# A fused embedding kernel: its head rebuilt, with the encodings interleaved into the turning of the weights

## The edit

- The small loads (parameters, x, scales) are issued by ScalarE; SyncE issues the eight mask and weight rows at once, with six mask buffers for three, and the parameters are turned at the third row.
- The first encoding (eight features groups of the first 256 rows) leaves the loop that masks w1, and stands in the first eight steps of the turning of w1.
- Tile 1's first block is made right after that of tile 0, into psB. All statistics and residuals of tiles 0 and 1 stand between the two turnings. Some squares of the ortho rows come later.
- The second encoding is in two stages: two slots while w2 is turned, six during tile 1's second block, which now stands in the head too. The tiles begin with tile 2.
- GpSimd's exponential of 640 columns waits for the end of tile 1's second block; the sines go ahead of it.
- The image groups are multiplied one batch later, the last three in batches 6 and 7; the loop covers batches 1 to 5.
- In text tiles the encodings of slots 0 and 1 both stand ahead of the row work.

```diff
-        MB = 3
+        MB = 6
...
         def group_of(g, j):
-            if isinstance(g, int) and g >= NB - 1:
-                return NB - 1 if (g, j) == (NB - 1, 1) else None
-            return g if j == 3 else None
+            if not isinstance(g, int):
+                return g - 1 if j == 3 else None
+            return {(NB - 2, 1): NB - 3, (NB - 2, 3): NB - 2, (NB - 1, 1): NB - 1}.get((g, j))
...
-            for j in range(TILES):
+            for j in range(2, TILES):
                 tile(0, j)
-            with eng.Fori(1, NB - 1) as g:
+            with eng.Fori(1, NB - 2) as g:
...
@block.tensor
             for r in range(KT):
...
-                if r < KT - 1:
-                    gather(0, r + 1, 0)
...
+            def next_gather(m):
+                if m < KT - 1:
+                    gather(0, m + 1, 0)
+            turn_weights(0, lambda r: w1_nat[:, r, :], lambda m: None, next_gather, encoded_product)
+            for h in range(2):
+                layer1(0, 1, 1, h, psB)
+            spread_sum(1, sq8[:, :], psT)
...
+            pe.wait_ge(w_scaled[1], 1)
+            pe.wait_ge(z_turned, 32)
+            turn_weights(1, w2_nat, before_w2, second_gather, lambda h, k: product2(h, k, (z_hi, z_lo)))
+            rest = KT - len(HEAD_SLOTS)
+            for h in range(2):
+                layer2(1, h, z_last, lambda k: gather(1, len(HEAD_SLOTS) + rest * h // 2 + k // 2, 1)
+                       if k % 2 == 0 and k // 2 < rest // 2 else None)
...
@block.vector
             for r in range(KT):
-                encode(0, r, 0, None, between_encoding(r))
+                dve.wait_ge(mask_spread, r + 1)
+                after(dve, masked, r - 1)
+                dve.tensor_scalar(bmask[:, r % 2, :], psA[:, r % 2, 0:32], 0.0, None, ALU.is_gt)\
+                    .then_inc(mask_read, 1)
+                if r < KT - 2:
+                    mask_sum(r + 2)
...
-                low(r, 0, r)
...
             def between(m):
+                if m < KT - 1:
+                    dve.wait_ge(scanned, m + 1)
+                    encode(0, m + 1, 0, None)
+                if m < KT:
+                    low(m, 0, m)
...
+            weights_low(0, w1, between)
+            flip_nibbles()
+            rows_low(0, 0, 0)
+            statistics(0, 0)
+            low_nibbles()
+            normalise(0, 0, rowcoef[:, 0:1])
+            residual(0, 0, 0)
+            residual(0, 0, 1)
+            statistics(1, 0)
+            rows_low(1, 1, 1)
+            statistics(0, 1)
+            high_nibbles()
+            normalise(1, 0, None)
+            build(0)
+            build(1)
+            normalise(0, 1, rowcoef[:, 1:2])
+            residual(1, 1, 0)
+            residual(1, 1, 1)
+            statistics(1, 1)
+            z_low(0)
+            build(2)
...
+            build(3)
+            weight_scale(1)
+            normalise(1, 1, None)
...
+            weights_low(1, w2, between_w2)
+            for d in range(len(HEAD_SLOTS), KT + 1):
+                if d < KT:
+                    dve.wait_ge(scanned, KT + d)
+                    second_encode(d)
...
@block.gpsimd
-            exp(tmp[5], tmp[3], tmp[1], tmp[2], tmp[4])
-
             tt(norm[:, :], ea, ea, ALU.mult)
...
+            pool.wait_ge(l2_done, 4)
+            exp(tmp[5], tmp[3], tmp[1], tmp[2], tmp[4])
```

More of the change, by code:

```diff
@@ L159, in fusion_kernel @@
                   .rearrange("p (a b) -> p a b", a=KT) for n in range(2)]
+        zr, zi = (zp[:, n, :, :].rearrange("p a b -> p (a b)") for n in range(2))
         NT = LOGS * H2
@@ L298, in _ @@
             load_idx(0, 1)
[L299 to L315, removed]
+            for r in range(KT):
                 load_w1(r)
@@ L347, in tile @@
                 i, q = TILES * g + j, 2 * g + j // 2
-                if not (isinstance(g, int) and g == 0 and j == 0):
+                if not (isinstance(g, int) and (g, j) == (0, 2)):
                     turn_z(i - 1, (z_hi, z_lo))
@@ L363, in tile @@
                         turn_h((j // 2 + 1) % 2, half)
+            sp.wait_ge(hot_ready, 1)
+            load_idx(1, 0)
+            turn_z(0, (z_hi, z_lo))
+            turn_z(1, z_last)
+            sp.wait_ge(hrow_ready, 2)
+            for half in range(2):
+                sp.wait_ge(lo_ready, KT + 4 * half + 4)
+                sp.sem_inc(turn_allowed, 1)
+                turn_h(1, half)
             whole(sp, tile)
@@ L401, in product1, with layer1 @@
                 wh, wl = (w[:, k, h * HD:(h + 1) * HD] for w in w1)
-                pe.matmul(psA[:, h, :], hi, wh, start=(k == 0), stop=False)
-                pe.matmul(psA[:, h, :], hi, wl, start=False, stop=False)
-                mm = pe.matmul(psA[:, h, :], lo, wh, start=False, stop=(k == KT - 1))
+                pe.matmul(bank[:, h, :], hi, wh, start=(k == 0), stop=False)
+                pe.matmul(bank[:, h, :], hi, wl, start=False, stop=False)
+                mm = pe.matmul(bank[:, h, :], lo, wh, start=False, stop=(k == KT - 1))
                 if k == KT - 1:
                     mm.then_inc(l1_done, 1)
-            def layer1(q, i, j, h):
-                after(pe, h1_ready, 2 * (i - 1) + h + 1)
+            def layer1(q, i, j, h, bank=psA):
+                if bank is psA:
+                    after(pe, h1_ready, 2 * (i - 1) + h + 1)
                 for k in range(KT):
@@ L422, in product2, with layer2 @@
                     mm.then_inc(l2_done, 1)
-            def layer2(i, h, z_cols):
+            def layer2(i, h, z_cols, between=lambda k: None):
                 after(pe, out_ready, 2 * (i - 1) + h + 1)
@@ L428, in layer2 @@
                 for k in range(KT):
+                    between(k)
                     product2(h, k, z_cols)
@@ L433, in token_group @@
                 pe.wait_ge(uy_ready, g + 1)
-                after(pe, tok_ready, 2 * g)
+                pe.wait_ge(tok_ready, 2 * g + 2)
                 for u in range(HG):
@@ L441, in token_group, with turn_weights @@
                         mm.then_inc(kmm_done, 1)
-            def turn_weights(l, nat, before, product):
+            def turn_weights(l, nat, before, behind, product):
                 for m in range(2 * KT + 3):
@@ L454, in turn_weights @@
                         mm.then_inc(w_turned[l], 1)
+                        behind(m)
                     if m >= 3:
@@ L506, in _, with encoded_product, before_w2, second_gather @@
             pe.wait_ge(centred, KT)
-            pe.wait_ge(mask_read, KT)
             pe.wait_ge(tok_taken, 3)
             pe.wait_ge(sig_read, 1)
[L510 to L521, removed]
+            def encoded_product(h, k):
+                if h == 0:
+                    pe.wait_ge(hi_ready, k + 1)
+                    pe.wait_ge(lo_ready, k + 1)
+                product1(0, h, k, psA)
+            def next_gather(m):
[5 more added lines that the diff above has]
+            spread_sum(1, sq8[:, :], psT)
+            def before_w2(m):
+                if m % KT == 0:
+                    pe.wait_ge(w2_built, 4 * (m // KT) + 4)
+                if m == 2:
+                    pe.wait_ge(h1_ready, 4)
+            def second_gather(m):
+                if m in HEAD_SLOTS:
+                    gather(1, HEAD_SLOTS.index(m), 1)
+            pe.wait_ge(w_scaled[1], 1)
[5 more added lines that the diff above has]
+                       if k % 2 == 0 and k // 2 < rest // 2 else None)
             def tile(g, j):
@@ L528, in slot @@
                         gather(q + 1, 4 * (j % 2) + s, (j // 2 + 1) % 2)
-                first, w2_turns = (isinstance(g, int) and (g, j) == (0, n) for n in range(2))
-                second = not (first or w2_turns)
                 slot(0)
[L534 to L539, removed]
+                layer1(q, i, j, 0)
                 slot(1)
[L541 to L544, removed]
+                layer1(q, i, j, 1)
                 if isinstance(g, int) and (g, j) == (NB - 1, 2):
                     spread_sum(2, kmax[:, :], psT)
[L547 to L552, removed]
+                slot(2)
                 group = group_of(g, j)
@@ L555, in tile @@
                     token_group(group)
+                second = not (isinstance(g, int) and (g, j) == (0, 2))
                 if second:
                     layer2(i - 1, 0, (z_hi, z_lo))
-                if not w2_turns:
-                    slot(3)
+                slot(3)
                 if second:
@@ L614, in std, with normalised @@
                     .then_inc(std_ready[l], 1)
+            def normalised(i, j):
+                act.wait_ge(ln_step[1], LNS * i + LN_OUT)
+                after(act, zlo_ready, i)
+                act.activation(z[:, :], hrow[j][:, :], ACT.Identity, bias=ln[1][:, 4:5],
+                               scale=ln[1][:, 3:4]).then_inc(z_ready, 1)
+                after(act, z_turned, 32 * i)
+                act.wait_ge(z_ready, i + 1)
+                act.activation(z_rows[0], z[:, :], ACT.Copy, scale=ZS).then_inc(zhi_ready, 1)
```

(139 more changed lines are left out.)

174 lines of the change are left out of this document (44 added, 130 removed).

## What the kernel has to compute

```python
def reference(x, x_txt, log_dt, B, inv_A_real, A_imag, codebook, weight, mask, packed, scales, ortho):
    # image part: 8 x 128 rows of 1024, from an S4D kernel per row
    dtA = A * exp(log_dt)[:, None]                     # A = -exp(inv_A_real) + 1j * A_imag
    Cc = Bc * Cc * (exp(dtA) - 1) / A                  # Cc from x
    h_img = 2 * einsum('chn,hnl->chl', Cc, exp(dtA[:, :, None] * arange(1024))).real
    # text part: 8 x 512 rows of 1024, trigram codes and a decaying mean along the rows
    c, c1, c2 = codebook[x_txt], shifted_by_one_row, shifted_by_two_rows
    h_txt = einsum('ts,bsd->btd', M, 0.7 * c * roll(c1, 1) * roll(c2, 2) + 0.3 * c)
    h = concatenate([h_img, h_txt], axis=1)
    w1 = weight * (sums of the 32 x 32 blocks of mask > 0, repeated)
    h = h + layernorm(h) @ w1.T
    w2 = (nibbles of packed - 8) * scales + ortho
    return h + layernorm(h) @ w2.T
```

## Baseline

| | us |
|---|---|
| median of three runs | 1036.73 (1034.87 to 1037.28) |
| profiled execution, its own time | 1032.88 |
| span in that profile | 1031.2 |
| TensorE busy in the span | 947.7 (92%) |
| VectorE busy | 693.9 (67%) |
| ScalarE busy | 455.6 (44%) |
| GpSimd busy | 373.4 (36%) |

### Its profile

The page is one execution under the profiler, slowest core; times in us unless marked ns, Lnnn a source line. Parts: engine busy times, 40 slices in busy tenths (PEclk is TensorE's granted clock), DMA queues, the critical chain, the costliest instruction groups (busy, mean ns, idle before and its releaser), DMA issues.

```text
span 1031.2 us, 14744 instructions
## 1 busy us (share of the span) xinstructions
PE 947.7 (92%) x4658; PEld 466.2 (45%) x4658; DVE 693.9 (67%) x1549; ACT 455.6 (44%) x780; POOL 373.4 (36%) x492
## 2 busy tenths in 40 slices
PE   3393589999999999999999999999999999999998
PEld 2151344544544454445445444544545444444443
DVE  6979978676677668676766776586768454444432
ACT  3783453434444444444444444444434455354321
POOL 3899689750192048007401910570084000000000
PEclk9997599999999999999999999999999999999999
DMA  8750122223222333332222224233222233322512
GB/s 270 257 148 13 28 66 63 67 62 67 62 67 61 77 69 88 73 74 66 61 66 61 66 61 94 58 82 87 61 61 62 62 79 90 78 62 62 123 42 62
DMA packets 184548, 81.39 MB, mean 79 GB/s; under 512 B 171840, under 2 KB 175040, under 8 KB 184512
## 3 DMA queue, kind: packets, MB, share of 16 engines
q1 hardware_dynamic: 184512, 80.94, 32.2%
HBM read 18.00 MB, written 20.97 MB: 38 GB/s over the span
## 4 chain that ended last, share of the span: by engine, by line
PE 47%; DVE 21%; ACT 10%; issue 8%; POOL 6%; DMA 4%; SPq 2%; DVEq 0%; ACTq 0%; POOLq 0%
PE psB L418 8%; PE psB L420 8%; PE psB L419 8%; PE psA L402 6%; PE psA L404 6%; PE psA L403 6%; DVE s L819 4%; DMA h_rows_lo<-s_lo 3%; DVE hrow L965 3%; PE psT L437 3%; ACT z L610 3%; DVE prod L811 2%; DVE s_lo L826 2%; DVE prod L807 2%; SPq L276 1%
## 5 line engine op out<-in xcount | busy, mean ns | idle before, releaser
L402 PE MATMUL psA<-w_hi,s_hi 128*128 128x512 f16 x640 | 243.6, 381 | 1.9 <-DVE w_lo L789 1.8
L404 PE MATMUL psA<-w_hi,s_lo 128*128 128x512 f16 x640 | 243.2, 380 | 0.0
L403 PE MATMUL psA<-w_lo,s_hi 128*128 128x512 f16 x640 | 243.2, 380 | 0.0
L418 PE MATMUL psB<-w_hi,z_hi 128*128 128x512 f16 x624 | 237.7, 381 | 3.7 <-DVE w_lo L789 3.7
L419 PE MATMUL psB<-w_lo,z_hi 128*128 128x512 f16 x624 | 237.7, 381 | 0.0
L420 PE MATMUL psB<-w_hi,z_lo 128*128 128x512 f16 x624 | 237.7, 381 | 0.0
L580 ACT ACTIVATE s_hi<-s 128x256 f16<-128x256 f32 x160 | 66.3, 414 | 236.5 <-DVE s L819 235.1
L610 ACT ACTIVATE z<-hrow,row_mean 128x1024 f32<-128x1024 f32 x80 | 91.9, 1148 | 137.6 <-DVE row_mean L946 69.5
L1284 POOL TENSOR_TENSOR zg<-zp,ones 128x80 f32<-128x80 f32 x16 | 6.1, 384 | 352.9 <-PE psT L437 352.8
L953 DVE SCALAR_TENSOR_TENSOR hrow<-psB,ws,hrow 128x512 f32<-128x512 f32 x80 | 59.7, 746 | 84.0 <-PE psB L420 83.8
L826 DVE TENSOR_TENSOR s_lo<-s,s_hi 128x256 f16<-128x256 f32 x160 | 85.3, 537 | 29.4 <-ACT s_hi L580 29.4
(11 more groups left out here) (207 smaller groups left out, 1335.4 us busy)
## 6 DMA issues: line engine op xcount, KB each, us to landing
out<-hrow SPq DMA_DIRECT2D x39, 512.0 KB, 3.1
tok<-in_L_attn_weight SPq DMA_DIRECT2D x8, 512.0 KB, 6.6
tok<-in_L_ffn_w_ortho SPq DMA_DIRECT2D x6, 512.0 KB, 4.2
w_hi<-in_L_ffn_base_packed SPq DMA_DIRECT2D x1, 2048.0 KB, 10.7
s<-in_L_attn_mask SPq DMA_DIRECT2D x3, 512.0 KB, 7.6
z_parts<-in_L_attn_mask SPq DMA_DIRECT2D x3, 512.0 KB, 6.2
idx<-in_x_txt SPq DMA_DIRECT2D x8, 129.0 KB, 3.3
idx<-in_x_txt SPq DMA_DIRECT2D x8, 128.0 KB, 3.2
```

What stands on the lines that cost most here:

```text
L402: pe.matmul(psA[:, h, :], hi, wh, start=(k == 0), stop=False)
L403: pe.matmul(psA[:, h, :], hi, wl, start=False, stop=False)
L404: mm = pe.matmul(psA[:, h, :], lo, wh, start=False, stop=(k == KT - 1))
L418: pe.matmul(psB[:, h, :], z_cols[0][:, k, :], wh, start=(k == 0), stop=False)
```

## On the chip

The edit hardly moved the run time (+0.33%).

The kernel after the change took 1039.19 us (median of 20 runs, 1037.38 to 1043.16), the kernel before on the same chips 1036.1 us (20 runs, 1032.58 to 1039.28). The ratio is 1.0033, 95% interval 1.0024 to 1.0041: slower by about 3.4 us, where 1020 us was forecast.

What follows compares the result with a forecast made beforehand. TensorE was taken to set the pace from 200 us, VectorE to bound the head. The head ending at 139 to 140 us instead of about 157 gains about 17; 2 us wait allowed, 1 perhaps saved: 1020 us, 1008 to 1031 eight times in ten.

Steps and rivals of the forecast that it cites:

- The head ends at 139 to 140 us: Head: masking to near 39 us, w1's turning 33, row work and first builds 29, w2's turning 27, tile 1's second block 11.
- Three more steps of products make that a gain of 17 us: Head's end: 32 steps of each block done, three more than before, which reaches that point at about 157 us; gain about 17.
- The tiles stay as they were, and one loop pass fewer may save 1 us: Text tiles from 200 us: TensorE sets the pace, no matmul taken out, gain only in the head; one pass fewer, 1 us.
- GpSimd's delay costs about 2 us of wait for the first group: Behind the head: exponential, powers and first group, some 105 us, needed about 105 us later; 2 us of wait allowed.
- The way to the other side: Row chain between the turnings latency bound, first group late by 15 us or more: about 1042 us; slower given 0.07.

## Looking back

### Why the prediction was wrong

**The cause of the outcome.** The change won some 7.5 us in the head and lost about 11 us in the text tiles, beside GpSimd. With GpSimd's doublings for all image groups but the first left out of both kernels, the new one took 1013.2 us and the old 1020.7 us (0.9795 and 0.9868 of the kernel before). So working beside these doublings cost the old kernel 13.7 us and the new one 24.6 us. The largest part is one collision in each batch from the second on: VectorE's last operation on the second block's input, 1.22 us long, falls behind a GpSimd copy of 2.34 us and takes 2.77; the encoding of the tile's last slot, which VectorE makes next, comes late, TensorE waits 2.55 to 2.66 us for it, and at half of these waits its clock falls to half for a few us. The new place of slot 1's encoding, alone in the old kernel, made these waits and cost 13 us (1046.6 us). Cutting GpSimd's two copies of the new kernel in four pieces each brought it to 1023.7 us, with that operation at 1.23 us and the waits at 0.97 to 1.13 us.

**The head ends at 139 to 140 us: right in the sum, in part by luck.** Tile 2 starts at 140.0 us. Masking was forecast to end at about 39 us and ended at 41.6. The turning of w1 took 32 us (33 forecast) and the row work 28 (29 forecast). The turning of w2 took 22 us where 27 was forecast, and tile 1's second block 16 where 11 was: two errors of 5 us that cancel. VectorE was busy for 88% of the time from 41.6 to 140 us, so that it bound the head, as was said.

**Three more steps of products make that a gain of 17 us: wrong, and the first step that failed.** The products done ahead were counted as time saved (the old kernel reaches the same count at 157 us), as if TensorE were steadily busy from there on. It is not: what limits tile 2 is VectorE's chain of encodings and row work. With tile 1's second block gone into the head, nothing of TensorE's covers this chain: it waits 4.4 and 5.4 us, and then runs at half clock up to 167 us. At tile 3 the lead is 5.7 us. With that block put back into tile 2, tile 3 started at 162.1 us instead of 162.7, so that in this kernel it had been worth nothing in the head. GpSimd's exponential, put behind the head, has a part in this: five of VectorE's operations in tile 2's chain take 7.7 us beside it, and 3.5 us in the kernel with the block put back, where it comes later. How much the block would have been worth without the exponential is not shown.

**The tiles stay as they were, and one loop pass fewer may save 1 us: wrong, and the step that turned the sign.** From tile 8 to tile 30 the new kernel lost 15.6 us on the old, 12.0 without the image group that was moved there. The prediction put this term at nothing: it took TensorE's 690 of 700 busy us between 200 and 900 us, and that no matmul is taken out of the tiles, as a reason to look at the head alone. It never priced the new place of slot 1's encoding, which adds no work but delays the row chain until it meets GpSimd's longest operations.

**GpSimd's delay costs about 2 us of wait for the first group: wrong in its place.** In the new kernel no wait of TensorE for a group shows behind the head: the first one is ready at 240 us, and the tile that takes it starts at 255. TensorE's waits in batch 1 come to 0.3 us. The price shows where slot 1's encoding is put back behind the row work and the rest of the change stays (1036.9 us, 2.2 thousandths slower than the old kernel). That kernel won 5.7 us on the new one between tiles 8 and 24, where it has no such collision. But it reached tile 8 3.8 us later, after waits in batch 1 beside the late exponential and behind the late first group, and it lost 0.7 us more from tile 24 on. There, in the batches with the last three groups, another of VectorE's operations falls behind GpSimd and takes 2.65 us for 1.28, and three waits of 2.3 us come.

**The way to the other side** that was named, a first group late by 15 us or more, is not the one that was taken. The time lies 8 us over 1031 us, the upper end that was forecast.

**What stays open.** The kernel with tile 1's second block put back took 1042.5 us, some 5 us over the change by the ratios. Its profiled execution was a fast one (1038.2 us) and doesn't show where; the mean granted clock was 0.973 to 0.977 in the others and 0.980 in that one. Of the 24.6 us beside GpSimd, the two copies explain some 14. Of the rest, about 9 us lie in the same six tiles, where waits of about 1 us stay with the copies in pieces; which of GpSimd's operations makes them was not tested.

### What to carry to other kernels

Products made ahead are a gain only where TensorE is the one that is late behind them: ask what covers the next tile's row chain when the filler is gone. Moving work within an engine's list changes no sum but moves every later operation against the other engines. Where VectorE and GpSimd run side by side, look at which of VectorE's operations will meet GpSimd's longest ones, and what waits behind it: the same operation's shortest and longest durations (1.22 and 2.78 us here) show such a meeting. Cutting the long GpSimd operations into short ones is a cheap test for it, and here was worth 14 us.

### What was not expected of the hardware

A single collision can cost more than the time that it adds to one operation. It made TensorE's wait some 1.6 us longer. But waits of 2.55 to 2.66 us on TensorE left the granted clock at 1.00 in three cases of six and took it to 0.50 in the other three, which cost 1.1 to 1.7 us more each; waits of 0.97 to 1.13 us never did. The Trainium skill, TensorE: Matmul & The Clock Gate, Part 1, says of the monitor of activity behind the clock that it runs freely and doesn't start anew with a kernel, so that the moment of a change of the clock differs from run to run. The trace fits this in that like waits of 2.6 us had both ends; that this is the reason is not shown.

Four pieces of 64x256 took GpSimd 4.21 us in all, where one of 64x1024 took 2.34: two of the pieces took 1.77 and 1.10 us and the others 0.72. VectorE's operation beside them was not held up (1.23 us), and no wait of TensorE for GpSimd shows in that kernel.
